# Spreading softmax reciprocals by step-zero weights in a two-layer attention kernel: the widened tile of the first layer goes

## Chip, core and metric

The kernel runs on one core of a Trainium2 chip. Its time is the device time in microseconds of one execution, and the number compared is the median of several executions. TensorE (PE) multiplies matrices, with its weight loads shown as PEld; VectorE is DVE, ScalarE is ACT, GpSimd is POOL, and SyncE (SP) issues the DMAs.

## What is computed

The input is an array of 128 channels by 256 by 256. It is normalised in 32 groups and goes through two attention layers, each with a residual. The first layer has 4 heads of 64 channels, and attends along the last axis for each of the 256 rows:

```python
x = (pair_rep - mu) * jax.lax.rsqrt(var + EPS) * ln_w + ln_b
q, k, v = proj(wq), proj(wk), proj(wv)
g = jax.nn.sigmoid(proj(wg_w) + wg_b.reshape(1, NH, C, 1, 1))
bias = jnp.einsum('hc,bcij->bhij', wb, x)
scores = jnp.einsum('bhcij,bhcik->bhijk', q, k) * scale + bias[:, :, None, :, :]
a = jax.nn.softmax(scores, axis=-1)
o = g * jnp.einsum('bhijk,bhcik->bhcij', a, v)
return jnp.einsum('oc,bcij->boij', wrep_w, o.reshape(...)) + wrep_b
```

The second layer has the same form with 8 heads of 32 channels, over 128 rows, and a bias that is not computed from the input.

## The kernel before

The instructions of each engine are written out by hand, in one program per engine, with semaphores between them. There are three stages. A first pass reads the input for the statistics and for the bias of the scores. The first layer then works through 256 rows, and the second layer through 128. In each layer `each_row` calls one function per engine and row: `row0` in the first layer, four rows to a turn of the loop. It is software-pipelined: while a row's scores are computed (`cur`), the row before is finished (`prv`) and the next row is projected (`nxt`). The head number `h` inside `row0` sets the order.

A row of the first layer has 256 queries, in two tiles (t) of 128. For each head TensorE forms the scores (`scores0`, L539), DVE subtracts the bias and finds the largest one (`bias_and_max`, L911), ACT takes the exponentials and their sum per query (`exponentials`, L742), TensorE turns the probabilities (`turn_probs`, L560), ACT copies them out of PSUM (L748), and TensorE multiplies by the values (`weigh_values`, L576, in two halves of two heads each, with 64 weight columns to a head). The two heads of a half write partitions 0 to 63 and 64 to 127.

The softmax sums are divided out late. They lie as 8 numbers in each of 128 partitions (4 heads by 2 tiles of queries), with the query in the partition. The output has channels in the partitions and queries along the free axis, so the reciprocals must be turned, and repeated over the 64 channels of each head. This is the place that the change touches:

- DVE, `invert_sums` (h = 0 of the next row): `v.reciprocal` gives `rinv` of 128x8 (L917), and a copy with an innermost step of zero widens it to `rwide` of 128x512 (L919). The semaphore `wide` then counts up.
- TensorE, `turn_sums` (h = 1 of the next row, behind the first half of `weigh_values`): waits for `wide`, and turns `rwide` by four 128x128 transposes into the PSUM bank `psJ[2]` (L585). The semaphore `r` then counts up.
- DVE, `gates_over_sums` (h = 2) multiplies this bank by the gates, `gate_outputs` (h = 3) multiplies the outputs, and TensorE applies the output weights (L636). DVE's L976 adds the residual and counts `fin`.

POOL works for two rows at a time, behind the `fin` of a pair's second row: `sum_pair` (L422, L423, L425), `residual_pair` (L431) and `norm_pair` (L403 to L415). All of these read and write SBUF.

Of the kernel before, what the change touches and what calls it, by code (L numbers as in the profile page):

```python
# [24 lines left out]
ALU = mybir.AluOpType  # L25
# [3 lines left out]
F16 = mybir.dt.float16  # L29

P = 128
BANK = 512
BIG = 3.0e38
GROUPS = 32
EPS_NORM = 1e-5


def wait(eng, sem, value):

    if isinstance(value, int) and value <= 0:  # L40
        return
    eng.wait_ge(sem, value)
# [28 lines left out]
def two_layers(nc, x, ln_w, ln_b, wq0, wk0, wv0, wg0, wb0, wg0_b, wrep, wrep_b,  # L71
               pair_bias1, wq1, wk1, wv1, wg1, wg1_b, wo1, bo1, ident, out):
    C, H, W = x.shape
    JT = W // P
    NH0 = wb0.shape[1]
    D0 = wq0.shape[1] // NH0
# [3 lines left out]
    MT = wq0.shape[1] // P  # L80
# [13 lines left out]
    with ExitStack() as ctx:  # L94
        def sb(name, shape, dt=F32):
            return ctx.enter_context(nc.sbuf_tensor(name, shape, dt))
# [8 lines left out]
        psJ = [ps[:, b, :].rearrange("p (t j) -> p t j", t=2) for b in (4, 5, 6)]  # L105
# [4 lines left out]
        ident_sb = sb("ident_sb", [P, P])  # L110
# [47 lines left out]
        HH0, HH1 = P // D0, P // D1  # L158
# [8 lines left out]
        nmax = sb("nmax", [P, 2, 2 * NH1])  # L167
        rsum = sb("rsum", [P, 2, 2 * NH1])
        rinv = sb("rinv", [P, 2 * NH1])
        rwide = sb("rwide", [P, JT, MT * P])  # L170
        gr_sb = sb("gr_sb", [P, MT, W])
        og_sb = sb("og_sb", [P, MT, W])
# [19 lines left out]
        setup_done = sem("setup_done")  # L192
# [9 lines left out]

        def layer_sems(n):
            names = ("s", "t", "av", "q", "k", "v", "g", "r", "out", "max", "exp", "qh", "qe", "kh", "ke", "ve", "ge",
                     "pt", "ptv", "den", "wide", "gr", "gate", "oh", "oe", "fin", "xh", "nstep", "ln", "sstep", "res", "xt", "xte", "seen")
            return {k: sem(f"l{n}_{k}") for k in names}

        S0, S1 = layer_sems(0), layer_sems(1)
# [31 lines left out]
        weight_loads += [(nbias1[:, h], pair_bias1[h].rearrange("(t p) k -> p t k", p=P)) for h in range(NH1)]  # L240
        WEIGHTS = 16 * len(weight_loads)
        CONSTS = 3
        SETUP_OPS = 4

        block = ctx.enter_context(nc.Block())

# [2 lines left out]
        def _(sp):  # L249
# [79 lines left out]

            sp.wait_ge(setup_done, SETUP_OPS)  # L330
            load_pair(0, 0)
# [41 lines left out]
        def _(pool):  # L373
# [2 lines left out]
            nc.gpsimd.memset(sum1[:], 0.0).then_inc(consts_set, 1)  # L376
            pool.wait_ge(weights_in, WEIGHTS)
            nc.gpsimd.tensor_scalar(nbias1[:], nbias1[:], -1.0, 0.0, ALU.mult, ALU.add).then_inc(setup_done, 1)

            nc.gpsimd.tensor_scalar(gb0[:], gb0[:], 0.5, 0.0, ALU.mult, ALU.add).then_inc(setup_done, 1)  # L380
            nc.gpsimd.tensor_scalar(gb1[:], gb1[:], 0.5, 0.0, ALU.mult, ALU.add).then_inc(setup_done, 1)
# [10 lines left out]
            for w, parts in whole:  # L392
                last = nc.gpsimd.tensor_tensor(parts[:, 1], w[:], parts[:, 0], ALU.subtract)
# [97 lines left out]
        def _(pe):  # L491
            mm = nc.tensor.matmul
# [87 lines left out]
            def turn_sums(S, r, bank):  # L580

                pe.wait_ge(S["wide"], r + 1)
                for m in range(MT):
                    for t in range(JT):
                        last = nc.tensor.transpose(psJ[bank][:, m, t * P:(t + 1) * P],  # L585
                                                   rwide[:, t, m * P:(m + 1) * P], ident_sb[:])
                last.then_inc(S["r"], 1)

            def row0(b, k, prv, cur, nxt):

                r = b * 4 + k
                k1 = (k + 1) % 4

                xr = [xparts[:, k1 // 2, a, (k1 % 2) * W:(k1 % 2 + 1) * W] for a in range(2)]

                def project(bank, w):
                    for m in range(MT):
                        for n, (a, c) in enumerate(PARTS):
                            last = mm(psJ[bank][:, m, :], w[:, a, m * P:(m + 1) * P], xr[c],  # L599
                                      start=(n == 0), stop=(n == 2))  # L600
                    return last

                for h in range(NH0):
                    if nxt and h == 0:
                        if k1 % 2 == 0:
                            pe.wait_ge(S0["ln"], (b + (k == 3)) * 2 + k1 // 2 + 1)
                        wait(pe, S0["ge"], r + 1)
                        project(0, split0["q"]).then_inc(S0["q"], 1)
                        wait(pe, S0["ve"], r + 1)
                        project(1, split0["k"]).then_inc(S0["k"], 1)  # L610
                    if cur:
                        scores0(r, h, k % 2, b * 2 + k // 2 + 1)
                    if cur and h >= 2:
                        turn_probs(S0, r, h - 2, NH0)
                    if prv and h < 2:
                        turn_probs(S0, r - 1, h + 2, NH0)
                    if prv and h == 1:
                        weigh_values(S0, r - 1, 0, NH0, D0, (k - 1) % 2)
                        wait(pe, S0["fin"], r - 1)
                        turn_sums(S0, r - 1, 2)  # L620
                    if prv and h == 2:
                        weigh_values(S0, r - 1, 1, NH0, D0, (k - 1) % 2)
                    if nxt and h == 2:
                        pe.wait_ge(S0["qe"], r + 2)
                        project(0, split0["g"]).then_inc(S0["g"], 1)
                    if nxt and h == 3:
                        pe.wait_ge(S0["ke"], r + 2)
                        for t in range(JT):
                            for n, (a, c) in enumerate(PARTS):
                                last = mm(psJ[1][:, t, :], xr[a][:, t * P:(t + 1) * P], split0["v"][:, c, :],  # L630
                                          start=(n == 0), stop=(n == 2))
                        last.then_inc(S0["v"], 1)
                    if prv and h == 3:
                        pe.wait_ge(S0["gate"], r)
                        for m in range(MT):
                            last = mm(psJ[2][:, 0, :], wrep_sb[:, m, :], og_sb[:, m, :],  # L636
                                      start=(m == 0), stop=(m == MT - 1))
                        last.then_inc(S0["out"], 1)
# [74 lines left out]
        def _(act):  # L713
# [22 lines left out]
            sqrt_of(5, 1, 2)  # L736
            act.wait_ge(setup_done, SETUP_OPS)

# [67 lines left out]
        def _(dve):  # L806
# [27 lines left out]
            v = nc.vector  # L834
# [29 lines left out]
            gr = gtot[:, 0, :]  # L864
# [24 lines left out]
            for r in range(PR):  # L889
# [4 lines left out]
            wide = [P, NH0 * JT, W]  # L894
# [5 lines left out]
                                   in1=flat[1], op0=ALU.mult, op1=ALU.subtract).then_inc(bias_ready, 1)  # L900
# [5 lines left out]
            def bias_and_max(S, r, h, nh, par, nbias):  # L906
# [5 lines left out]
                                           ALU.add, ALU.min, nmax[:, par, 2 * h + t:2 * h + t + 1])  # L912
                last.then_inc(S["max"], 1)

            def invert_sums(S, r, nh, par):
                dve.wait_ge(S["exp"], (r + 1) * nh * 2)
                v.reciprocal(rinv[:, 0:nh * JT], rsum[:, par, 0:nh * JT]).then_inc(S["den"], 1)  # L917
                dve.wait_ge(S["den"], r + 1)
                v.tensor_copy(rwide[:].rearrange("p t (h e) -> p t h e", h=nh),  # L919
                              rinv[:, 0:nh * JT].rearrange("p (h t) -> p t h", t=JT).unsqueeze(3)  # L920
                              .to_broadcast([P, JT, nh, MT * P // nh])).then_inc(S["wide"], 1)
# [26 lines left out]
            def row0(b, k, prv, cur, nxt):  # L948
                r = b * 4 + k
                par = (k + 1) % 2  # L950
                for h in range(NH0):
                    if nxt and h == 0:
                        low_part(qk_sb[:, par, 1], qk_sb[:, par, 0], psJ[0], -SCALE0, S0["qh"], S0["qe"], r + 2)
                    if prv and h == 3:
                        gate_outputs(S0, r - 1)
                    if cur:
                        bias_and_max(S0, r, h, NH0, k % 2, nbias0)
                    if prv and h == 0:
                        invert_sums(S0, r - 1, NH0, par)
                    if nxt and h == 0:  # L960
                        low_part(qk_sb[:, par, 3], qk_sb[:, par, 2], psJ[1], 1.0, S0["kh"], S0["ke"], r + 2)
                    if prv and h == 2:
                        gates_over_sums(S0, r - 1, 2, par)
                    if nxt and h == 3:
                        copy_values(S0, r + 1, 1, par)
                    if prv and h == 3:

                        kp = (k - 1) % 4
                        pair, half = kp // 2, kp % 2
                        dve.wait_ge(S0["out"], r)  # L970
                        if half == 0:
                            i = b - (k == 0)
                            dve.wait_ge(S0["res"], i * 2 + pair + 1)
                            wait(dve, S0["sstep"], (i * 2 + pair - 1) * 3)
                            wait(dve, c_stored[pair], i * 16)
                        v.tensor_tensor(x1[:, pair, half * W:(half + 1) * W], psJ[2][:, 0, :],  # L976
                                        xres[:, pair, half * W:(half + 1) * W], ALU.add).then_inc(S0["fin"], 1)
# [86 lines left out]
```

## Time and profile before

| | us |
|---|---|
| median of 3 executions | 4869.17 |
| lowest and highest | 4867.91, 4870.14 |
| profiled execution: its span, the one time that the page gives of it | 4874.6 |
| busy: PE, DVE, ACT, POOL | 4590.1, 3974.1, 3814.8, 2183.1 |

The span is cut into stages by the first and last rows of each layer: the first pass ends at about 361 us, and the first layer runs to about 2930 us. A line of the timeline gives the start in us, the duration in us, the engine, the source line, what is written from what, and in square brackets how long the engine had been idle and who ended that. TensorE's matmuls are pipelined, so their recorded durations overlap, and what one costs is read from the distance between starts, or from the chain of waits, which counts each stretch of time once.

### The profile page before, as it was taken

The page shows a single profiled execution, that of the slowest core. Times are in us where ns is not written, and L with a number is a line of the kernel's source. Part 1 is how long each engine was busy: PE and PEld are TensorE (multiplying, and loading weights), DVE is VectorE, ACT ScalarE, POOL GpSimd, SP SyncE. Part 2 cuts the span into 40 slices and gives each one's busy share as a digit, 9 for nine tenths or more (in the row PEclk, how much of TensorE's full clock was granted, in tenths as well). Part 3 has the DMA queues.
Part 4 walks back from the last instruction along what each step waited for, and adds up shares of the span by engine and source line. Part 5 has one row for each costly group of instructions (what it writes and reads, how often), then busy time and mean ns, then how long its engine had stood idle before and what let it go on. Part 6 is the DMA issues. An engine that isn't in the chain of part 4 may idle for free.

```text
span 4874.6 us, 136268 instructions
## 1 busy us (share of the span) xinstructions
PE 4590.1 (94%) x40196; PEld 3608.2 (74%) x40196; DVE 3974.1 (82%) x12015; ACT 3814.8 (78%) x11656; POOL 2183.1 (45%) x1950
## 2 busy tenths in 40 slices
PE   4549999999999999999999998999999999999999
PEld 0007777777777777777777776888888888888887
DVE  6767888878887888878887886888888888888888
ACT  3437888888888888888888886888888888888887
POOL 3005555555555555555555543333333333333333
PEclk7769999999999999999999999999999999999999
DMA  9874444554454445554444443444434444344443
GB/s 332 323 272 126 129 131 132 133 135 131 131 132 129 130 131 132 133 135 130 132 132 129 130 118 82 106 106 105 108 104 106 106 106 108 104 106 106 106 107 92
DMA packets 492432, 648.94 MB, mean 133 GB/s; under 512 B 82672, under 2 KB 319600, under 8 KB 492400
## 3 DMA queue, kind: packets, MB, share of 16 engines
q1 hardware_dynamic: 492400, 648.55, 48.2%
q8 instruction: 16, 0.26, 0.0%
q14 instruction: 16, 0.13, 0.0%
HBM read 242.42 MB, written 70.25 MB: 64 GB/s over the span
## 4 chain that ended last, share of the span: by engine, by line
PE 85%; DVE 8%; DMA 3%; SPq 2%; issue 2%; ACT 1%; POOL 0%; DVEq 0%; POOLq 0%; ACTq 0%
PE ps L560 16%; PE ps L576 13%; PE ps L599 11%; PE ps L654 10%; PE ps L539 8%; PE ps L550 5%; PE ps L636 5%; PE ps L585 4%; DVE rwide L919 4%; PE ps L630 3%; PE ps L702 3%; PE ps L690 3%; DVE ps L911 2%; DMA p_sb<-in_ln_b_dram 1%; PE ps L507 1%
## 5 line engine op out<-in xcount | busy, mean ns | idle before, releaser
L742 ACT ACTIVATE p_sb<-ps,nmax 128x256 f32<-128x256 f32 x4096 | 1915.7, 476 | 499.2 <-DVE nmax L911 486.3
L911 DVE CUSTOM_DVE_ANT_0 ps<-ps,nbias 128x256 f32<-128x256 f32 x4096 | 1661.6, 447 | 420.2 <-PE ps L550 225.0
L560 PE MATMUL ps<-ident_sb,p_sb 128*128 128x128 f32 x8192 | 1230.0, 273 | 0.3 <-ACT p_sb L742 0.3
L748 ACT ACTIVATE pT_sb<-ps 128x512 f32<-128x512 f32 x1664 | 1004.0, 603 | 122.7 <-PE ps L560 118.4
L560 PEld LDWEIGHTS ps<-ident_sb,p_sb 128*128 128x128 f32 x8192 | 960.0, 141 | 24.6 <-ACT p_sb L742 0.9
L742 ACT ACTIVATION_READ_ACCUMULATOR p_sb<-ps,nmax 128x1 f32 x4096 | 834.6, 204 | 0.0
L576 PE MATMUL ps<-pT_sb,v_sb 128*64 128x256 f32 (+1 forms) x8192 | 829.1, 388 | 0.0
L944 DVE SCALAR_TENSOR_TENSOR qk_sb<-ps,qk_sb 128x512 f16<-128x512 f32 x768 | 528.6, 688 | 201.9 <-ACT qk_sb L766 196.0
L539 PE MATMUL ps<-stacked 128*128 128x256 f16 x4096 | 615.9, 273 | 4.1 <-DMA stacked<-qk_sb 2.8
L422 POOL TENSOR_TENSOR sqr<-x 128x512 f32<-128x512 f32 x128 | 133.0, 1039 | 1067.9 <-DVE x L976 1067.9
L911 DVE DVE_READ_ACCUMULATOR2_ANT nmax<- 128x1 f32 x4096 | 579.4, 141 | 0.0
L576 PEld LDWEIGHTS ps<-pT_sb,v_sb 128*64 128x64 f32 (+1 forms) x8192 | 355.2, 122 | 246.4 <-issue 85.6
L454 POOL TENSOR_TENSOR ya<-ya,mean_r 128x512 f32<-128x512 f32 x128 | 164.3, 1283 | 622.7 <-DMA ya<-x_dram 617.0
L539 PEld LDWEIGHTS ps<-stacked 128*128 128x128 f16 x4096 | 401.1, 98 | 46.4 <-DMA stacked<-qk_sb 3.1
L460 POOL TENSOR_TENSOR sq<-ya,bo_sb 128x512 f32<-128x512 f32 x128 | 163.5, 1277 | 553.1 <-DVE sq L1018 553.1
L550 PE MATMUL ps<-stacked 128*128 128x256 f16 x2048 | 393.8, 274 | 3.9 <-ACT p_sb L742 2.5
L755 ACT ACTIVATE th_sb<-ps,gb 128x256 f32<-128x256 f32 x768 | 325.0, 483 | 17.1 <-PE ps L654 1.0
L507 PE MATMUL ps<-ya,wb_sb 128*32 128x512 f32 x256 | 180.4, 847 | 154.7 <-DVE ya L814 153.5
L919 DVE COPY rwide<-rinv 128x512 f32<-128x512 f32 x384 | 301.9, 786 | 13.2
L585 PE MATMUL ps<-ident_sb,rwide 128*128 128x128 f32 x1536 | 240.9, 279 | 63.0 <-DVE rwide L919 63.0
L935 DVE TENSOR_TENSOR og_sb<-ps,gr_sb 128x512 f32<-128x512 f32 x384 | 265.7, 692 | 40.8 <-PE ps L576 1.0
L403 POOL TENSOR_TENSOR xln<-x_in,mean_r 128x512 f32<-128x512 f32 x128 | 162.2, 1267 | 302.1 <-DVE tall L902 292.5
(129 smaller groups left out, 8096.7 us busy)
## 6 DMA issues: line engine op xcount, KB each, us to landing
stacked<-qk_sb SPq DMA_DIRECT2D x3072, 64.0 KB, 2.0
stacked<-qk_sb SPq DMA_DIRECT2D x1024, 128.0 KB, 2.3
x_in<-in_x_dram SPq DMA_DIRECT2D x128, 256.0 KB, 3.1
w_in<-in_ln_w_dram SPq DMA_DIRECT2D x128, 256.0 KB, 3.4
b_in<-in_ln_b_dram SPq DMA_DIRECT2D x128, 256.0 KB, 3.6
x_dram<-x SPq DMA_DIRECT2D x128, 256.0 KB, 2.3
ya<-x_dram SPq DMA_DIRECT2D x128, 256.0 KB, 2.7
out_dram<-sq SPq DMA_DIRECT2D x128, 256.0 KB, 2.2
```

What stands on the lines that cost most here:

```text
L539: last = mm(psS[h % 2][:, t, :], stacked0[:, par, hh, 0, m, t * P:(t + 1) * P], stacked0[:, par, hh, 1 + a, m, :], start=(a == 0), stop=(a ...
L550: last = mm(psS[h % 2][:, t, :], stacked1[:, par, hh, 0, m, t * P:(t + 1) * P], stacked1[:, par, hh, 1, m, :], start=True, stop=True)
L560: last = nc.tensor.transpose(psT[h % 2][:, u, t * P:(t + 1) * P], p_sb[:, h % 4, t, u * P:(u + 1) * P], ident_sb[:])
L576: last = mm(psO[lo:lo + d, m, :], v_sb[:, par, u, h * d:(h + 1) * d], pT_sb[:, h, u, :], start=(u == 0), stop=(u == JT - 1), skip_group_ch ...
L585: last = nc.tensor.transpose(psJ[bank][:, m, t * P:(t + 1) * P], rwide[:, t, m * P:(m + 1) * P], ident_sb[:])
L599: last = mm(psJ[bank][:, m, :], w[:, a, m * P:(m + 1) * P], xr[c], start=(n == 0), stop=(n == 2))
L654: last = mm(psJ[bank][:, m, :], w[:, a, c, m * P:(m + 1) * P], xnT[:, e, c, :], start=(c + n == 0), stop=(c == MT - 1 and n == 2))
L742: nc.scalar.activation(p_sb[:, h % 4, t, :], psS[h % 2][:, t, :], ACT.Exp, bias=nmax[:, par, 2 * h + t:2 * h + t + 1], scale=-1.0, accum_o ...
L748: nc.scalar.activation(pT_sb[:, h], psT[h % 2], ACT.Copy).then_inc(S["pt"], 1)
L911: last = v.tensor_tensor_reduce(psS[h % 2][:, t, :], psS[h % 2][:, t, :], nbias[:, h, t, :], 1.0, BIG, ALU.add, ALU.min, nmax[:, par, 2 * ...
L919: v.tensor_copy(rwide[:].rearrange("p t (h e) -> p t h e", h=nh), rinv[:, 0:nh * JT].rearrange("p (h t) -> p t h", t=JT).unsqueeze(3) .to_ ...
L944: v.scalar_tensor_tensor(out=dst.rearrange("p m j -> p (m j)"), in0=src.rearrange("p m j -> p (m j)"), scalar=scale, in1=high.rearrange("p ...
```

## The change

In the first layer alone, `rwide` is no longer made. DVE takes the same reciprocal, and then writes two float16 halves of it: the reciprocal times 256, rounded to float16 (a `tensor_scalar` of 128x8), and what the rounding left (a `scalar_tensor_tensor` of 128x8, with `rinv` and the first half as its two inputs). A new semaphore `rhi` stands between the two, and `wide` counts behind the second. There is also a wait for `r`, so that the halves are not written over while TensorE reads them.

TensorE loads one column of such a half as 64 weight columns (a step of zero) and multiplies by an identity divided by 256, in float16. For each of 4 output blocks it takes 2 halves by 2 heads, so 16 matmuls of 64 weight columns and 128 moving columns replace four transposes. The scaled identity `ident_part` is made once by POOL, in the setup. The second layer keeps `invert_sums` and `turn_sums`.

```diff
+        rinv_parts = sb("rinv_parts", [P, 2, NH0 * JT], F16)
+        ident_part = sb("ident_part", [P, P], F16)
...
+            nc.gpsimd.tensor_scalar(ident_part[:], ident_sb[:], 1.0 / RSCALE, 0.0, ALU.mult, ALU.add).then_inc(setup_done, 1)
...
+            def spread_sums0(r):
+
+                pe.wait_ge(S0["wide"], r + 1)
+                for m in range(MT):
+                    for t in range(JT):
+                        for a in range(2):
+                            for hh in range(HH0):
+                                c = (m * HH0 + hh) * JT + t
+                                last = mm(psJ[2][hh * D0:(hh + 1) * D0, m, t * P:(t + 1) * P],
+                                          rinv_parts[:, a, c:c + 1].to_broadcast([P, D0]), ident_part[:],
+                                          start=(a == 0), stop=(a == 1), skip_group_check=True)
+                last.then_inc(S0["r"], 1)
...
-                        turn_sums(S0, r - 1, 2)
+                        spread_sums0(r - 1)
...
+            def invert_sums0(r, par):
+                dve.wait_ge(S0["exp"], (r + 1) * NH0 * 2)
+                v.reciprocal(rinv[:, 0:NH0 * JT], rsum[:, par, 0:NH0 * JT]).then_inc(S0["den"], 1)
+                dve.wait_ge(S0["den"], r + 1)
+                wait(dve, S0["r"], r)
+                dve.sem_inc(S0["seen"], 1)
+                v.tensor_scalar(rinv_parts[:, 0], rinv[:, 0:NH0 * JT], RSCALE, None, ALU.mult).then_inc(S0["rhi"], 1)
+                dve.wait_ge(S0["rhi"], r + 1)
+                v.scalar_tensor_tensor(out=rinv_parts[:, 1], in0=rinv[:, 0:NH0 * JT], scalar=RSCALE,
+                                       in1=rinv_parts[:, 0], op0=ALU.mult, op1=ALU.subtract).then_inc(S0["wide"], 1)
...
-                        invert_sums(S0, r - 1, NH0, par)
+                        invert_sums0(r - 1, par)
```

DVE's instructions around the place, in a middle row of the first layer of the kernel before, with the semaphores that each waits for:

```order
L911 ISA nmax 128x1
L917 RECIPROCAL rinv<-rsum 128x8 [waits l0_exp]
L919 COPY rwide<-rinv 128x512 [waits l0_den]
L944 SCALAR_TENSOR_TENSOR qk_sb<-ps,qk_sb 128x512 [waits l0_kh]
L908 REGISTER_ALU
```

The same place in the changed kernel, whose lines have other numbers:

```order
L929 ISA nmax 128x1
L934 REGISTER_ALU
L935 RECIPROCAL rinv<-rsum 128x8 [waits l0_exp]
L939 TENSOR_SCALAR rinv_parts<-rinv 128x8 [waits l0_den,l0_r]
L941 SCALAR_TENSOR_TENSOR rinv_parts<-rinv,rinv_parts 128x8 [waits l0_rhi]
L973 SCALAR_TENSOR_TENSOR qk_sb<-ps,qk_sb 128x512 [waits l0_kh]
```

One copy has become two small instructions, the second of which waits for the first; what follows is the same.

TensorE's instructions in the changed kernel behind the first half of `weigh_values` (L581 there):

```order
L581 MATMUL ps<-pT_sb,v_sb 64x256 [waits l0_gate,l0_ve,l0_pt]
L581 MATMUL ps<-pT_sb,v_sb 64x256 x3
L602 MATMUL ps<-ident_part,rinv_parts 64x128 [waits l0_wide,l0_fin]
L602 MATMUL ps<-ident_part,rinv_parts 64x128 x15
L544 MATMUL ps<-stacked 128x256 [waits l0_exp]
L544 MATMUL ps<-stacked 128x256 x3
```

The 16 new matmuls stand where the four transposes of L585 stood, and wait for the same semaphores.

## Rows read from the trace of the kernel before

**Rows 1.** The chain that ended last, shares of the span by engine (page).
```profile
PE 85%; DVE 8%; DMA 3%; SPq 2%; issue 2%; ACT 1%; POOL 0%; DVEq 0%; POOLq 0%; ACTq 0%
```
**Rows 2.** Windows, the first layer: busy time of each engine, granted clock, DMA.
```profile
core 0: us, PE busy (x) PEld busy (x) DVE busy (x) ACT busy (x) POOL busy (x), PEclk, DMA share, GB/s
361.00:2930.00 2569.00, 2492.60 (x20474) 1967.31 (x20476) 2045.60 (x6144) 2063.60 (x6146) 1427.85 (x1277) 1.00 0.49 130
```
**Rows 3.** Waits of PE: who waited for whom, us in total, times, longest.
```profile
PE ps L585 <- DVE rwide L919: 63.0, 128, 0.5
```
**Rows 4.** Timeline of PE, two rows of the first layer from 1506 us.
```profile
1507.91 0.63 PE L585 MATMUL ps<-ident_sb,rwide 128*128 128x128 f32 x4 [0.49 <-DVE rwide L919]
1508.37 0.60 PE L539 MATMUL ps<-stacked 128*128 128x256 f16 x4
...
1516.56 1.08 PE L576 MATMUL ps<-pT_sb,v_sb 128*64 128x256 f32 x8
1517.58 0.65 PE L585 MATMUL ps<-ident_sb,rwide 128*128 128x128 f32 x4
1518.07 0.60 PE L539 MATMUL ps<-stacked 128*128 128x256 f16 x4
...
1527.84 0.63 PE L585 MATMUL ps<-ident_sb,rwide 128*128 128x128 f32 x4 [0.49 <-DVE rwide L919]
```
**Rows 5.** Timeline of DVE, the same two rows.
```profile
1506.02 0.20 DVE L917 RECIPROCAL rinv<-rsum 128x8 f32<-128x8 f32 x1
1506.25 1.51 DVE L919 COPY rwide<-rinv 128x512 f32<-128x512 f32 x1
...
1516.48 0.43 DVE L919 COPY rwide<-rinv 128x512 f32<-128x512 f32 x1
```
**Rows 6.** Timeline of POOL, the same time.
```profile
1506.20 1.27 POOL L425 TENSOR_TENSOR sum<-sum,sqr 128x512 f32<-128x512 f32 x1
1507.47 0.85 POOL L431 TENSOR_SCALAR xres<-x_in,rb 128x512 f32<-128x512 f32 x1
```
**Rows 7.** One line each: instructions, their duration in ns least/median/most, first and last start.
```profile
L919 DVE COPY rwide<-rinv x384: 426/427/1512, 390.4 to 4864.7; 128x512 f32<-128x512 f32 x192
...
L431 POOL TENSOR_SCALAR xres<-x_in,rb x128: 691/849/859, 369.1 to 2902.8; 128x512 f32<-128x512 f32 x128
...
L816 DVE TENSOR_TENSOR sum<-sum,abuf x32: 1212/1219/2178, 8.9 to 323.8; 128x1024 f32<-128x1024 f32 x32
...
L415 POOL TENSOR_TENSOR xparts<-xln,xparts x128: 1151/1159/1165, 367.9 to 2889.9; 128x512 f16<-128x512 f32 x128
```
**Rows 8.** Timeline of the setup, POOL and DVE.
```profile
58.77 2.13 POOL L393 TENSOR_TENSOR q_parts<-w_in,q_parts 128x512 f16<-128x512 f32 x1
...
59.81 2.17 DVE L818 TENSOR_TENSOR sum<-sum,sq 128x1024 f32<-128x1024 f32 x1
...
60.86 2.13 POOL L393 TENSOR_TENSOR k_parts<-w_in,k_parts 128x512 f16<-128x512 f32 x1
```
**Rows 9.** Lines of DVE, small instructions: busy us, mean ns of one, idle before.
```profile
L886 DVE COPY mean_r<-st 128x256 f32<-128x256 f32 x3 | 0.9, 295 | 0.1
...
L856 DVE TENSOR_SCALAR st<-st 128x32 f32<-128x32 f32 x2 | 0.4, 181 | 0.1
...
L871 DVE TENSOR_SCALAR st<-tall 128x1 f32<-128x1 f32 x1 | 0.2, 153 | 0.0
```
**Rows 10.** The chain in order of time: start us, us, what.
```profile
1512.71 0.87 PE ps L636 x4
1513.58 1.31 PE ps L599 x12
...
1516.63 1.01 PE ps L576 x8
```
**Rows 11.** Timeline of PE's weight loads, from 1516.50 to 1516.65 us.
```profile
1516.56 0.20 PEld L576 LDWEIGHTS ps<-pT_sb,v_sb 128*64 128x64 f32 x4 [0.17 <-ACT pT_sb L748]
```

More of the change, by code:

```diff
@@ L35 @@
 EPS_NORM = 1e-5
+RSCALE = 256.0
 def wait(eng, sem, value):
@@ L204, in layer_sems @@
             names = ("s", "t", "av", "q", "k", "v", "g", "r", "out", "max", "exp", "qh", "qe", "kh", "ke", "ve", "ge",
-                     "pt", "ptv", "den", "wide", "gr", "gate", "oh", "oe", "fin", "xh", "nstep", "ln", "sstep", "res", "xt", "xte", "seen")
+                     "pt", "ptv", "den", "rhi", "wide", "gr", "gate", "oh", "oe", "fin", "xh", "nstep", "ln", "sstep", "res", "xt", "xte", "seen")
             return {k: sem(f"l{n}_{k}") for k in names}
@@ L242, in two_layers @@
         CONSTS = 3
-        SETUP_OPS = 4
+        SETUP_OPS = 5
         block = ctx.enter_context(nc.Block())
```

## The prediction

> **What bounds the kernel now.** I read the chain first: 85% of it is PE [rows 1]. Then the windows: in the first layer PE is busy for 2492.60 of 2569 us at a granted clock of 1.00 (the 2.4 GHz level), and no other engine for more than 2063.60 [rows 2]. So every nanosecond added to PE there counts, and of the other engines only what PE waits for. PE's waits name one thing in this layer: L585 waits for the widening copy L919 128 times, 63.0 us in all [rows 3]. There are 256 rows, so it is every second one.
>
> The timelines show why. In the row at 1507.91 PE stood idle for 0.49 us before L585; at 1517.58 it did not wait [rows 4]. The copy that lasts 0.43 us in the second row lasts 1.51 us in the first [rows 5], where it comes 0.05 us behind the start of POOL's L425 [rows 6]. In the second row POOL has long finished. I call them the held row and the free row. Held rows are 10.26 us long (1517.58 to 1527.84), free rows 9.67 (1507.91 to 1517.58) [rows 4]: 0.59 us apart, 128 times.
>
> The delay has a clear form. The copy ends at 1507.76, as a copy of 0.427 us would that began at 1507.33, shortly before the recorded end of L425 at 1507.47 [rows 5 to 7]. And L431, POOL's next, lasts 0.849 us instead of 0.691 [rows 6, 7]: it was held for 0.16 us by the copy. The two engines take turns, one whole instruction at a time. The setup shows the same for DVE instructions with two SBUF inputs: L818 (1024 elements) lasts 2.17 us beside POOL's L393, and each begins inside the other [rows 8], where the same instruction of L816 alone takes 1.21 [rows 7]. The reciprocal is not held: 0.20 us beside L425 [rows 5].
>
> **The change on PE.** Four transposes become 16 matmuls of 64 weight columns and 128 moving ones. What one costs is not in the trace. The nearest rows are L576, which has 64 weight columns and alternates the two halves of the array in the same way. Its 8 matmuls take 1.01 us, 0.126 each, against 0.87/4 = 0.217 for L636 of the same type and columns [rows 10]: the halves work side by side. Its loads too: four begin and end within 0.20 us [rows 11]. L599 gives 1.31/12 = 0.109 us for 256 float16 columns, so 128 take 0.055 [rows 10]. With halves side by side: 8 x 0.055 = 0.44 us, what the transposes cost now (1517.58 to 1518.07 is 0.49 for four and the step to L539, [rows 4]). The bounds: 0.44 below, since 128 columns can't stream faster; 16 x 0.055 = 0.88 if the halves take turns; 16 x 0.109 = 1.74 if every pair of load and matmul takes what the shortest takes now. I take 0.44, since L576 is the nearest in form.
>
> What moves is the switch between the forms of 64 and 128 columns. In the free row L576 starts at 1516.56; four steps of 0.217 and a first load of 0.05 end at 1517.48, and L585 starts at 1517.58: 0.09 for the switch [rows 4, 10]. Now the spread follows L576 in the same form and the switch comes behind it. Free row: 1517.48 + 0.44 + 0.09 + 0.02 = 1518.03 for L539 instead of 1518.07, so -0.04. In the held row PE switched while it waited; L539 starts 0.61 us behind the copy's end (1507.76 to 1508.37). Now it is 0.12 to the first load (0.14 to L585 less a few hundredths), 0.05 for it, 0.44, 0.09 and 0.02: 0.72, so about +0.10. Per pair of rows +0.06, in all 128 x 0.06 = +8 us.
>
> The Trainium skill, "TensorE: Matmul & The Clock Gate", section "Back-to-back issue gap", gives about 81 ns for a pair of load and matmul of 128 columns in a stream. By it 16 would take 1.30 us, an estimate, 0.86 more than now per row, 220 us in all, and the time would be 5152. The trace speaks against it by the side-by-side halves of L576.
>
> **The change on DVE.** The copy goes; a `tensor_scalar` and a `scalar_tensor_tensor` of 8 elements come. The first takes between 0.153 (1 element) and 0.181 (32) [rows 9], so 0.16; the second 0.17 by the same rows; between them 0.03, as from the end of L917 to L919 (1506.22 to 1506.25) [rows 5]. In the free row that is 0.36 us against 0.43, and PE is busy with L576 until 1517.48, 0.57 us behind the copy's end at 1516.91: nothing on the path, either way. If that cover were gone, it would gain 0.07.
>
> In the held row all hangs on which of the two POOL holds. The second has two SBUF inputs, like L818, and is held by POOL [rows 8]. For the first I compare its kind: a copy takes 295 ns for 256 elements [rows 9] and 427 for 512 [rows 7], 0.516 per element on 163; a two-input instruction 1.03 per element (1212 for 1024 [rows 7]). From 153 ns for one element the `tensor_scalar` of 32 would be at 185 at the slow rate and at 163 + 17 = 180 at the copy's. It is at 181 [rows 9]. So I take it to be of the copy's kind, and held. The rhythm is then: it begins to work at 1507.33, like the copy, and ends at 1507.49. The second starts at 1507.52. But POOL's L431, recorded from 1507.47, also wants its turn. It was held for 0.16 us by a copy that ended at 1507.76, so it asked at 1507.60 or, if the copy let go before its recorded end, earlier: two neighbours of 1.21 and 1.16 us alone (L816, L415 [rows 7]) take 2.09 in turns (58.77 to 60.86 [rows 8]), so 0.28 of the pair is lead-in and tail. A DVE instruction also needs its lead-in before it asks. Lead-in and tail of DVE's share over 0.08, with which POOL comes first; I take half of 0.28, so POOL is first, by 0.06.
>
> Then the second instruction waits out L431: it would end 0.691 behind 1507.47, at 1508.16, and let go 0.14 before, as L425 did; the second ends 0.17 behind that, at 1508.19, where the copy ended at 1507.76: +0.43. The bounds are -0.07 (it goes first, and ends at 1507.69) and +0.43.
>
> No new queueing follows: behind it on DVE stands L944, whose result is needed a row later, and the next maximum, which moves with PE.
>
> **The rest** costs nothing: `ident_part` is one more POOL instruction in the setup, among those that run around 60 us [rows 8], while the layer starts at 361 [rows 2]; the wait for `r` is met a row earlier.
>
> **The sum**: 128 x (0.43 + 0.06) = +63 us. The profiled span of 4874.6 is 5.4 above the median of 4869.17, 0.1%, and I add to the median: 4932.
>
> The Trainium skill, "SBUF — State Buffer", section "Who interferes with whom", says that DVE's copy, cast and tensor_scalar can use a second pair of ports, shared with GpSimd, and that an instruction with two SBUF inputs contends with a GpSimd one that reads SBUF; whoever issues first holds it to its end. By it the small tile buys no freedom from POOL, and two lock-takers stand where one stood; the sum is the one above. The trace agrees for the copy (427 and 1512 ns) and for two inputs (1.21 and 2.17 us); no run here shows it for 8 elements.
>
> **The rivals.**
> 1. The second DVE instruction slips in ahead of L431. `wide` comes 0.07 earlier in the held row: 128 x (-0.07 + 0.06), about 0: 4868. For it: the margin is only 0.06.
> 2. Only the second is held, since the first is too small for the copy's mode. It asks at 1506.47 (1506.25 + 0.16 + 0.03, and a hundredth or two), works from 1507.33 and ends at 1507.50: -0.26 + 0.06, x 128 = -25: 4844. It decides as soon as the first gets through beside L425. For it: 181 against 185 is a thin difference.
> 3. Neither is held, which is what a tile of 8 instead of 512 elements suggests. Then `wide` comes at 1506.65, PE does not wait for it, and the held row becomes a free one, with -0.04 in both: -(0.59 + 0.08) x 128 = -86: 4783. It decides from a `wide` ahead of 1507.42, where PE's idle time begins in the held row (0.49 before 1507.91). Against it: L818.
> 4. The halves of the array take turns in the spread: +0.44 x 256 = +113 on top of any of these, 4982 on rival 1 and 5045 on the forecast. It decides from 0.055 us per step upwards: each further 0.01 is 8 x 256 x 0.01 = 20 us. Against it: L576. The skill's 81 ns would be this rival at twice its price.
>
> **How the numbers follow.** Forecast 0.48, rival 1 0.19, rival 2 0.14, rival 3 0.08, rival 4 0.11. A difference under 0.2% (10 us) can't be told from none here. Slower is the forecast and rival 4, 0.59; same is rival 1, 0.19; faster are rivals 2 and 3, 0.22. The forecast's own range is 4910 to 4955 (a step of 0.065 instead of 0.055 is +20). The range for all runs from below rival 2 to rival 4 on rival 1: 4838 to 4985; rival 3 and rival 4 on the forecast stay out.
>
> **What would show it.** The first small instruction lasting about 1.2 us in held rows and the second about 0.7, with L431 at 0.69: the forecast. The second short and L431 delayed a little: rival 1. The first at 0.16 and the second at 1.0: rival 2. Both at 0.17 and no PE wait: rival 3. The spread's 16 matmuls taking about 0.5 us in the chain shows its price right; 0.9 or more, rival 4. Free rows should stay at 9.6 us; held rows should go to 10.8. The prediction falls if held rows get shorter than 10.2.

## The result: slower, and the profile after

| | us |
|---|---|
| before, median of 4 (range) | 4869.66 (4867.91 to 4875.86) |
| changed kernel, median of 4 (range) | 4932.27 (4929.28 to 4937.51) |
| ratio, 95% interval | 1.0127 (1.0113 to 1.0142) |
| span of the profiled execution, before and after | 4874.6, 4927.5 |

The change costs 62.6 us. In the traces it all lies in the first layer: from the first to the last start of the step that turns the reciprocals (L585 before, L602 after) it is 2537.2 us before and 2599.2 after, 62.0 more. Ahead of that stretch the profiled execution of the changed kernel is 6.8 us shorter (391.6 and 384.8), and behind it 2.3, which is why the two spans differ by only 52.9; there the change adds only one POOL instruction, in the setup.

The line numbers of the changed kernel are larger: L939 and L941 are the two small DVE instructions, L602 is the spread, L544 stands for L539 and L581 for L576, and POOL's L430 and L436 are the old L425 and L431. TensorE's wait at this place, which answers to [rows 3]:

```profile
PE ps L602 <- DVE rinv_parts L941: 113.6, 127, 0.9
```

It has grown from 63.0 to 113.6 us, from 0.49 to 0.90 each time, and still comes in every second row. PE's timeline answers to [rows 4]: the start, the duration, and in brackets the idle time ahead.

```profile
1507.76 0.64 PE L602 MATMUL ps<-ident_part,rinv_parts 128*64 128x128 f16 x16 [0.90 <-DVE rinv_parts L941]
1508.33 0.61 PE L544 MATMUL ps<-stacked 128*128 128x256 f16 x4
...
1516.53 1.08 PE L581 MATMUL ps<-pT_sb,v_sb 128*64 128x256 f32 x8
1517.44 0.62 PE L602 MATMUL ps<-ident_part,rinv_parts 128*64 128x128 f16 x16
1517.99 0.61 PE L544 MATMUL ps<-stacked 128*128 128x256 f16 x4
...
1528.18 0.64 PE L602 MATMUL ps<-ident_part,rinv_parts 128*64 128x128 f16 x16 [0.90 <-DVE rinv_parts L941]
```

From spread to spread a free row is 9.68 us long (1507.76 to 1517.44; 9.67 before) and a held row 10.74 (1517.44 to 1528.18; 10.26 before). DVE's timeline, which answers to [rows 5], first the held and then the free row:

```profile
1505.46 0.20 DVE L935 RECIPROCAL rinv<-rsum 128x8 f32<-128x8 f32 x1
1505.85 1.10 DVE L939 TENSOR_SCALAR rinv_parts<-rinv 128x8 f16<-128x8 f32 x1 [0.18 <-DVE rinv L935]
1506.98 0.63 DVE L941 SCALAR_TENSOR_TENSOR rinv_parts<-rinv,rinv_parts 128x8 f16<-128x8 f32 x1
...
1516.66 0.17 DVE L939 TENSOR_SCALAR rinv_parts<-rinv 128x8 f16<-128x8 f32 x1 [0.25 <-DVE rinv L935]
1516.87 0.17 DVE L941 SCALAR_TENSOR_TENSOR rinv_parts<-rinv,rinv_parts 128x8 f16<-128x8 f32 x1
```

And POOL's, as in [rows 6]:

```profile
1505.64 1.28 POOL L430 TENSOR_TENSOR sum<-sum,sqr 128x512 f32<-128x512 f32 x1
1506.90 0.71 POOL L436 TENSOR_SCALAR xres<-x_in,rb 128x512 f32<-128x512 f32 x1
```

The lines form a staircase. An instruction of 8 elements takes 0.17 us in the free row. In the held row the first one takes 1.10 and ends at 1506.95, 0.03 behind the recorded end of L430 (1505.64 + 1.28 = 1506.92). The second takes 0.63 and ends at 1507.61, as L436 does (1507.61). L436 itself is back at 0.71 us, from 0.85 in [rows 6]: it is the one that went first.

### The profile page after: what moved, and what is told of

It is laid out like the page before. It is cut to its first block, busy times and chain, and to the rows that moved or that the text cites. A ratio compares the mean times of both kernels' runs of the same rounds, so it can differ in the third digit from the quotient of the medians.

```text
span 4927.5 us, 142987 instructions
## 1 busy us (share of the span) xinstructions
PE 4592.1 (93%) x43268; PEld 3623.3 (74%) x43268; DVE 3986.5 (81%) x12271; ACT 3820.6 (78%) x11656; POOL 2164.6 (44%) x1951
## 4 chain that ended last, share of the span: by engine, by line
PE 84%; DVE 8%; DMA 3%; issue 2%; SPq 2%; ACT 1%; POOL 0%; DVEq 0%; POOLq 0%; ACTq 0%
PE ps L565 16%; PE ps L581 13%; PE ps L617 11%; PE ps L672 10%; PE ps L544 8%; PE ps L555 5%; PE ps L654 4%; PE ps L648 3%; PE ps L720 3%; PE ps L708 3%; DVE rinv_parts L939 3%; PE ps L602 3%; DVE rinv_parts L941 2%; DVE ps L929 2%; DMA abuf<-in_ln_b_dram 1%
## 5 line engine op out<-in xcount | busy, mean ns | idle before, releaser
L581 PE MATMUL ps<-pT_sb,v_sb 128*64 128x256 f32 (+1 forms) x8192 | 829.1, 388 | 0.0
L544 PE MATMUL ps<-stacked 128*128 128x256 f16 x4096 | 617.9, 273 | 4.9 <-DMA stacked<-qk_sb 3.1
L581 PEld LDWEIGHTS ps<-pT_sb,v_sb 128*64 128x64 f32 (+1 forms) x8192 | 354.8, 122 | 247.0 <-issue 85.7
L544 PEld LDWEIGHTS ps<-stacked 128*128 128x128 f16 x4096 | 379.9, 98 | 67.6 <-DMA stacked<-qk_sb 3.8
L968 DVE COPY v_sb<-ps 128x512 f32<-128x512 f32 x384 | 264.7, 689 | 17.9 <-PE ps L648 2.1
L784 ACT ACTIVATE qk_sb<-ps 128x512 f16<-128x512 f32 x256 | 152.9, 597 | 161.6 <-PE ps L617 161.6
```

Of the source, the lines that this page charges most:

```text
L544: last = mm(psS[h % 2][:, t, :], stacked0[:, par, hh, 0, m, t * P:(t + 1) * P], stacked0[:, par, hh, 1 + a, m, :], start=(a == 0), stop=(a ...
L581: last = mm(psO[lo:lo + d, m, :], v_sb[:, par, u, h * d:(h + 1) * d], pT_sb[:, h, u, :], start=(u == 0), stop=(u == JT - 1), skip_group_ch ...
```

## Experiments

Theory: each of the two small instructions waits out one whole POOL instruction, because it wants something that POOL uses too: the first as an instruction with SBUF on both sides of the copy's kind, the second as one with two SBUF inputs. SBUF on both sides is not enough: the reciprocal L935 has it too, and takes 0.20 us in the held row, beside POOL's L428 (recorded from 1504.41 for 1.28 us), as in the free one (from 1516.22). The rival explanation is the new chain itself, two dependent instructions and 16 matmuls in place of one copy and four transposes. Each comparison has its own executions of the kernel before on the same chip, so the ratios are compared.

**Reciprocals in PSUM, for both small instructions.** `rp` is a corner of the PSUM bank that the spread fills afterwards.

```diff
+        rp = psJ[2][:, 1, 0:NH0 * JT]
...
-                v.reciprocal(rinv[:, 0:NH0 * JT], rsum[:, par, 0:NH0 * JT]).then_inc(S0["den"], 1)
+                v.reciprocal(rp, rsum[:, par, 0:NH0 * JT]).then_inc(S0["den"], 1)
...
-                v.tensor_scalar(rinv_parts[:, 0], rinv[:, 0:NH0 * JT], RSCALE, None, ALU.mult).then_inc(S0["rhi"], 1)
+                v.tensor_scalar(rinv_parts[:, 0], rp, RSCALE, None, ALU.mult).then_inc(S0["rhi"], 1)
...
-                v.scalar_tensor_tensor(out=rinv_parts[:, 1], in0=rinv[:, 0:NH0 * JT], scalar=RSCALE,
+                v.scalar_tensor_tensor(out=rinv_parts[:, 1], in0=rp, scalar=RSCALE,
```

> The changed kernel, with one difference: DVE writes the 8 reciprocals into PSUM (a corner of the bank that the spread fills later), so neither small instruction has a second SBUF input or SBUF on both sides. Theory (each of the two waits out one POOL instruction in turn-taking at shared ports): both last about 0.2 us in every row, TensorE no longer waits at the spread, all rows are as long as free rows (about 9.65 us), and the time is about 4785 us. Rival (the added dependency between the two small instructions and the 16 matmuls cost the time, not POOL): the chain on DVE is as long as in the changed kernel, and the time stays at 4925 us or above.

Measured: 4798.25 us against 4874.37, ratio 0.9844 (0.9831 to 0.9858). The two instructions by line, with their duration in ns least/median/most:

```profile
L940 DVE TENSOR_SCALAR rinv_parts<-ps x256: 165/167/168, 395.3 to 2856.2; 128x8 f16<-128x8 f32 x128
```

```profile
L942 DVE SCALAR_TENSOR_TENSOR rinv_parts<-ps,rinv_parts x256: 165/166/168, 395.5 to 2856.4; 128x8 f16<-128x8 f32 x128
```

None of the 256 is held, and TensorE's wait at the spread is gone from its list. The chain has the same two dependent instructions and the same matmuls as the changed kernel, so the rival falls. By the ratios this is 2.8% less than the changed kernel, some 138 us, and it is faster than the kernel before. The gain on the kernel before is 76 us, where the theory gave 84: the mean pair of rows went from 19.90 us (2537.2/127.5) to 19.30.

**The kernel before, with the copy reading PSUM.**

```diff
+                src = psJ[2][:, 1, 0:nh * JT] if S is S0 else rinv[:, 0:nh * JT]
...
-                v.reciprocal(rinv[:, 0:nh * JT], rsum[:, par, 0:nh * JT]).then_inc(S["den"], 1)
+                v.reciprocal(src, rsum[:, par, 0:nh * JT]).then_inc(S["den"], 1)
...
-                              rinv[:, 0:nh * JT].rearrange("p (h t) -> p t h", t=JT).unsqueeze(3)
+                              src.rearrange("p (h t) -> p t h", t=JT).unsqueeze(3)
```

> The kernel before, with one difference: in the first layer the reciprocals lie in PSUM, and the widening copy reads them there. Theory (POOL holds the copy only because it has SBUF on both sides): the copy lasts about 0.69 us, like the other copies of 128x512 out of PSUM, in every row and never 1.5; it is done before TensorE comes to it, so the 128 waits of 0.49 us go and the held rows lose 0.59 us: 4869 - 75 = 4794 us. Rival (the widened tile itself is what costs): a copy of 0.69 instead of 0.43 us makes it no faster than 4869.

Measured: 4810.37 us against 4874.37, ratio 0.9873 (0.9858 to 0.9888). The copy by line:

```profile
L920 DVE COPY rwide<-ps x256: 690/691/693, 393.8 to 2863.0; 128x512 f32<-128x512 f32 x128
```

A copy that is slower than the free one (0.691 against 0.427 us) makes the kernel 64 us faster, since it is never held: the widened tile was not the trouble. Of the 75 us expected 11 are missing, and no run follows that up. The run above is another 12 us faster, 0.05 per row. I put that down to the spread, since TensorE waits for the sums in neither run and the free row of the changed kernel gained as much; in the first layers of the two traces the difference is 8.3 us (2469.5 and 2461.2).

**One small instruction at a time.** In each of the next two, a second reciprocal writes to PSUM, and one of the two small instructions reads it there:

```diff
+                v.reciprocal(rp, rsum[:, par, 0:NH0 * JT]).then_inc(S0["den"], 1)
+                dve.wait_ge(S0["den"], (r + 1) * 2)
```

First, only the first of them reads PSUM:

> The changed kernel, but the first small instruction reads the reciprocals from PSUM (a second reciprocal instruction, some 0.2 us, writes them there) and the second still has two SBUF inputs. Theory: the first is free, the second alone waits for one POOL instruction (the sum of squares), and is done 0.26 us ahead of where the old copy was in the held row: about 4845 us, with the first at 0.2 us and the second at about 1.0 in every second row. Rival (dependency and matmuls cost the time): 4932 us or a little more.

Measured: 4852.05 us against 4874.37, ratio 0.9959 (0.9944 to 0.9974). The timeline of DVE, a free row and a held one:

```profile
1505.95 0.17 DVE L941 TENSOR_SCALAR rinv_parts<-ps 128x8 f16<-128x8 f32 x1 [0.19 <-DVE ps L937]
1506.15 0.17 DVE L943 SCALAR_TENSOR_TENSOR rinv_parts<-rinv,rinv_parts 128x8 f16<-128x8 f32 x1
...
1515.62 0.17 DVE L941 TENSOR_SCALAR rinv_parts<-ps 128x8 f16<-128x8 f32 x1 [0.18 <-DVE ps L937]
1515.82 0.81 DVE L943 SCALAR_TENSOR_TENSOR rinv_parts<-rinv,rinv_parts 128x8 f16<-128x8 f32 x1
```

Then, only the second:

> The changed kernel, but the second small instruction reads the reciprocals from PSUM (again with a second reciprocal instruction) and the first has SBUF on both sides. Theory: the first alone waits for one POOL instruction, the second follows at once in 0.2 us; the pair ends about where the old copy ended, and with +0.06 us per pair of rows on TensorE the time is about 4870 us. Rival (dependency and matmuls): 4932 us or a little more.

Measured: 4877.14 us against 4874.37, ratio 1.0005 (0.9996 to 1.0014).

```profile
1507.49 0.17 DVE L941 TENSOR_SCALAR rinv_parts<-rinv 128x8 f16<-128x8 f32 x1 [0.25 <-DVE ps L937]
1507.70 0.17 DVE L943 SCALAR_TENSOR_TENSOR rinv_parts<-ps,rinv_parts 128x8 f16<-128x8 f32 x1
...
1517.10 1.02 DVE L941 TENSOR_SCALAR rinv_parts<-rinv 128x8 f16<-128x8 f32 x1 [0.18 <-DVE ps L937]
1518.15 0.17 DVE L943 SCALAR_TENSOR_TENSOR rinv_parts<-ps,rinv_parts 128x8 f16<-128x8 f32 x1
```

In both, the one that reads SBUF alone is held, and the other is not. So each kind is held by itself, `tensor_scalar` on 8 elements too. Against the run in which neither is held (4798.25 us, on the same chip) holding the second alone costs 54 us, and holding the first alone 79. The kernel before, which has one copy held, stands at 76, so one held instruction is what it had already; only with both held is the time 1.3% above it. These two runs come near the times of rival 2 and rival 1. TensorE's wait at the spread is 28.1 us in the first of them and 54.2 in the second, against 113.6 in the changed kernel.

**The residual in two halves.** POOL's L436 becomes two instructions of 128x256.

```diff
-                nc.gpsimd.tensor_scalar(xres[:, par], x_in[:, par], 1.0, rb0[:, 0:1], ALU.mult, ALU.add
-                                        ).then_inc(S0["res"], 1)
+                for lo in (0, PW // 2):
+                    last = nc.gpsimd.tensor_scalar(xres[:, par, lo:lo + PW // 2], x_in[:, par, lo:lo + PW // 2], 1.0,
+                                                   rb0[:, 0:1], ALU.mult, ALU.add)
+                last.then_inc(S0["res"], 1)
```

> The changed kernel, but POOL makes the residual (128x512, the instruction that the second small one waits out) in two instructions of 128x256. Theory (turns change at whole instructions): the second small instruction gets its turn behind the first half, some 0.2 to 0.25 us earlier, in each of 128 held rows: 128 x 0.2 to 0.25 = 26 to 32 us less than the changed kernel's 4932, so about 4903 us; its duration in held rows falls from 0.63 to about 0.4 us. Rival (POOL's queue holds DVE until it is empty or waits, or the wait has another cause): no change, 4932 us.

Measured: 4903.69 us against 4867.92, ratio 1.0067 (1.005 to 1.0084). DVE's timeline, a held row:

```profile
1515.05 1.10 DVE L941 TENSOR_SCALAR rinv_parts<-rinv 128x8 f16<-128x8 f32 x1 [0.18 <-DVE rinv L937]
1516.18 0.41 DVE L943 SCALAR_TENSOR_TENSOR rinv_parts<-rinv,rinv_parts 128x8 f16<-128x8 f32 x1
```

The second instruction is held for half the residual: 0.41 us instead of 0.63, 0.22 less, which is 28 us in 128 rows. TensorE's wait falls by as much, from 113.6 to 85.9 us, and of the 62.6 us lost 35.8 are left, so 27 are back. It is this POOL instruction that holds it, and the turn changes at its end.

**The residual behind the second small instruction.** One more wait in POOL's program:

```diff
                 wait(pool, S0["fin"], p * 2 - 2)
+                wait(pool, S0["wide"], p * 2 - 1)
                 pool.sem_inc(S0["seen"], 1)
```

> The changed kernel, but POOL's residual instruction also waits for the semaphore that the second small instruction counts up, so the second always goes ahead of it. Theory (the order of arrival at that one place decides, by less than 0.1 us): the second lasts about 0.17 us in every row instead of 0.63 in the held ones, the halves are done 0.46 us earlier in 128 rows: 4932 - 59 = 4873 us, the time of rival 1. Rival (the second is long because of the first, not because of the residual): no change, 4932 us, or longer for POOL's wait.

Measured: 4876.48 us against 4870.77, ratio 1.0011 (1.0002 to 1.0021). The second instruction and the residual, by line:

```profile
L942 DVE SCALAR_TENSOR_TENSOR rinv_parts<-rinv,rinv_parts x256: 166/167/1181, 383.9 to 2924.0; 128x8 f16<-128x8 f32 x128
```

```profile
L437 POOL TENSOR_SCALAR xres<-x_in,rb x128: 692/692/693, 361.9 to 2898.4; 128x512 f32<-128x512 f32 x128
```

Nothing was made shorter here, only the order at one place was turned round, and 57 of the 62.6 us are gone. TensorE's wait is 55.0 us, where it was 63.0 in the kernel before and 113.6 in the changed one. So most of the loss is the price of coming second there. Why POOL came first by so little in the changed kernel (L436 is recorded from 1506.90, L941 from 1506.98) was argued ahead, and no run moved that moment by degrees.

**One head after the other in the spread**, on the kernel with both reciprocals in PSUM, where TensorE does not wait:

```diff
-                for m in range(MT):
-                    for t in range(JT):
-                        for a in range(2):
-                            for hh in range(HH0):
+                for hh in range(HH0):
+                    for m in range(MT):
+                        for t in range(JT):
+                            for a in range(2):
```

> As the run with the reciprocals in PSUM (4798 us, no wait at the spread), but the 16 matmuls of the spread go through all 8 of one head before the other, so the two halves of the array are used one after the other. If the halves worked side by side there: 16 steps of about 0.055 us instead of 8, +0.44 us per row, 256 rows: +113, about 4911 us. If they never did (each matmul costs its 0.028 in either order): no change, 4798 us.

Measured: 4856.78 us against 4867.92, ratio 0.9974 (0.9963 to 0.9985). The spread in the chain of waits, in order of time, first with the heads in alternation and then one after the other:

```profile
1508.00 0.45 PE ps L603 x16
```

```profile
1505.25 0.69 PE ps L603 x16
```

Alternation is worth 0.24 us per row. Neither expectation holds: 0.44 more was forecast for two halves one after the other. Three windows of the timeline that begin ahead of the spread and end at 1505.30, 1505.52 and 1505.72 count the matmuls begun by then:

```profile
1505.08 0.39 PE L603 MATMUL ps<-ident_part,rinv_parts 128*64 128x128 f16 x4
```

```profile
1505.08 0.64 PE L603 MATMUL ps<-ident_part,rinv_parts 128*64 128x128 f16 x12
```

```profile
1505.08 0.81 PE L603 MATMUL ps<-ident_part,rinv_parts 128*64 128x128 f16 x15
```

Four begin in the first 0.22 us, one per 0.055; eight in the next 0.22; three in the last 0.20. In the middle both halves are at work, so the second head's matmuls begin before the first head's are all through. That is how I read it; the rows do not tell the heads apart. The single starts in the trace fit it: they fall into two rows of eight, about 0.056 apart, one from 1505.08 to 1505.47 and one from 1505.31 to 1505.73. Why the second row begins when half of the first has gone, no run shows.

## Why the prediction held, and where it did not

The time forecast was 4932 and the time measured 4932.27. That they agree to 0.3 us is luck: the interval of the ratio alone spans 55 to 69 us of loss, and smaller misses below cancel. Step by step:

- **What bounds the kernel.** Right: TensorE's path in the first layer, every second row.
- **The first small instruction is of the copy's kind.** It is held, as forecast: 1.10 us in held rows, and 0.17 free; with its input in PSUM it is never held. But the reading behind it did not decide that. The slow rate was counted from 153 ns and the copy's from 163. From 153 both ways, 32 elements come to 185 at the slow rate and 169 at the copy's, and 181 is nearer the slow one; from 163 they come to 196 and 180. Here the right outcome was partly luck. That POOL holds it is shown; that a rate like the copy's is the reason is not.
- **POOL's residual goes ahead of the second.** Right, by the order of recorded starts and by the run that turns it round. The margin of 0.06 us came from taking half of 0.28, a choice that no row gave. The forecast put the end of the second 0.43 us later than the old copy's. Counted from the end of POOL's sum of squares, the copy ended 0.29 us behind it (1507.76 and 1507.47, [rows 5, 6]) and the second instruction 0.69 (1507.61 and 1506.92): 0.40.
- **The spread on TensorE.** In the held row 0.72 us from the end of DVE's work to L544 was forecast, and it is 0.72 (1507.61 to 1508.33), against 0.61 before. In the free row L581 to L544 went from 1.51 to 1.46 us (1516.53 to 1517.99), -0.05 where -0.04 was forecast. The price of 0.44 us for 16 matmuls is 0.45 in the chain where nobody waits (L603 in the run with both reciprocals in PSUM, above).
- **The sum.** A pair of rows went from 19.93 to 20.42 us, +0.49 as summed. The wait took 50.6 of the 62.6 us (113.6 - 63.0). The later switch in held rows, less the gain in free ones, is 0.06 a pair, 8 us. The last 4 us, 0.03 a pair, are not traced; they stand where the forecast's 0.43 was 0.03 too long.
- **The step that missed** is the gap between the reciprocal and the first small instruction. It was put at 0.03 us, as from the reciprocal to the copy; it is 0.18 in held and 0.25 in free rows. It cost nothing here: in held rows POOL's L430 ends later still, and in free rows the halves end at 1517.04, 0.40 ahead of TensorE. Had the halves been on the path in free rows, the sum would have been some 28 us too low (an estimate: 128 x 0.22).
- **The rivals' times.** Rival 1 was put at 4868; the run that forces its order gave a ratio of 1.0011, and the one in which the second instruction needs no turn 1.0005. Rival 2, -25 us, gave -20 (0.9959). Rival 3, -86 us, gave -76 (0.9844): the pair of rows is 19.30 us and not 19.26, and the mean pair before is 19.90, not the 19.93 of the pair in [rows 4]. Rival 4's price, 0.44 us per row, was too high for heads that merely come one after the other (0.24); with the alternation as written it did not occur.

The Trainium skill, "SBUF — State Buffer", section "Who interferes with whom", says that a DVE `tensor_scalar` can contend with GpSimd for a shared pair of ports, and that an instruction with two SBUF inputs contends with a GpSimd one that reads SBUF. The trace agrees, for 8 elements: 1.02 us for the first alone and 0.81 for the second alone, where either is 0.17 when its input comes from PSUM. The Trainium skill, "TensorE: Matmul & The Clock Gate", section "Back-to-back issue gap", gives about 81 ns for a pair of load and matmul of 128 columns. Here, with 64 weight columns, 16 pairs took 0.45 us, 0.028 each, with the heads in alternation, and 0.69, 0.043 each, with one after the other; the measurement decides.

## What to carry to other kernels

Where one engine's instructions wait for another's, as DVE's for POOL's here, their own length hardly counts: 0.17 us of work took 1.10 and 0.63. What counted is how many such instructions stand one behind the other, since each waited out an instruction of the other engine. Before a long instruction is split into short ones, look at where each of them reads and writes. Moving one operand to PSUM ended these waits here, and this alone was worth 1.3% on the old kernel and 2.8% on the changed one, at no change in what is computed. The order counted too: letting POOL's residual come later gave back 57 of the 62.6 us.

## What the runs showed of the hardware that was not expected

- In DVE's program 0.18 to 0.25 us lay between the reciprocal and the first small instruction, where a wait for two semaphores and a count stand; where one wait stands it was 0.03 ([rows 5], 1506.22 to 1506.25). Which of the three costs the time, no run shows.
- Matmuls with 64 weight columns, all the same column of SBUF by a step of zero, began two per 0.056 us with the heads in alternation (16 in 0.45). With one head after the other the first four and the last four began one per 0.056, which I read as one half of the array at work.
- Eight matmuls for one half followed by eight for the other took 0.69 us, not the 0.9 of 16 x 0.055: by the starts, the two rows of eight overlap.
